# A transformer block with conditioning: the order of loads, saves and weight splits ahead of its first batch is changed

## The diff under test

The padding keys are loaded as ScalarE's second transfer and turned into rows first of all on GpSimd; the loads of x of batches 2 and 3 and of the first part of the second MLP weights are issued behind the padding rows and the first rows. q of batch 0 is saved by SyncE, k by ScalarE, and ScalarE loads its half of the rows before it rounds the projection weights. The transposes of the bias columns stand inside the modulation, whose "+1" is added in the same operation as the bias. The v weights are rounded by ScalarE and their low part is made by GpSimd, where VectorE did both. VectorE's scaling of the q weights comes behind the copy of the q and k bias rows.

```diff
                 eng.dma_start(stack[row:row + D, t].rearrange("d s m n -> d s (m n)").bitcast(F32),
                               src).then_inc(stack_loaded[t], 16)
 
+        def save_first(eng, t, x0, split):
+
+            eng.wait_ge(split, t + 1)
+            eng.dma_start(parts[0, x0:x0 + 2, t].rearrange("x d h n -> (d h) x n"),
+                          qk[:, x0:x0 + 2, t].bitcast(F32)).then_inc(first_saved[t], 16)
+
+        def load_first(eng, half):
+
+            for t in range(2):
+                eng.wait_ge(first_saved[t], 32)
+                load_rows(eng, 0, t, half)
+
         def heads_apart(w, c, half):
 
             return w[:, c, 0:2 * H].rearrange("p (t d h m) -> p t h m d", h=2, m=4, d=D)[:, :, half]
...
                 sp.dma_start(bias[:, t], attn_bias[t * P:(t + 1) * P, :]).then_inc(ld_bias, 16)
                 sp.dma_start(mask_raw[:, t], attn_mask[t * P:(t + 1) * P, :]).then_inc(ld_bias, 16)
             sp.dma_start(wproj_raw, w_proj.rearrange("(t p) n -> p t n", p=P)).then_inc(ld_proj, 16)
-            load_x(2)
-            load_x(3)
 
             def load_w2(n):
 
                 if n:
                     sp.wait_ge(w_split, 10 + n)
                 sp.dma_start(w2_raw, w_mlp2.rearrange("(t p) n -> p t n", p=P)[:, 2 * n:2 * n + 2]).then_inc(ld_w2, 16)
-
-            load_w2(0)
 
             sp.wait_ge(pad_rows_ready, 2)
             sp.dma_start(pad_scores, pad_rows[:, 1]).then_inc(pad_saved, 16)
...
                 sp.dma_start(parts[bass.ds(b, 1), x0:x0 + 2].rearrange("o x j d h n -> (o d h) (x j) n"),
                              qk[:, x0:x0 + 2].rearrange("p x j n -> p (x j) n").bitcast(F32)).then_inc(parts_saved, 16)
 
-            def load_half(b, t, halves=(0, 1)):
-
-                for half in halves:
+            def load_half(b, t):
+
+                for half in range(2):
                     load_rows(sp, b, t, half)
 
             def next_stack(b):
...
             sp.wait_ge(pad_saved, 16)
             place_pads(0, 0)
             place_pads(0, 1)
-            for j in range(2):
-                for x0, split in ((Q_LO, q_split), (K_HI, k_split)):
-                    sp.wait_ge(split, j + 1)
-                    sp.dma_start(parts[0, x0:x0 + 2, j].rearrange("x d h n -> (d h) x n"),
-                                 qk[:, x0:x0 + 2, j].bitcast(F32)).then_inc(first_saved[j], 16)
+            load_x(2)
             for t in range(2):
-                sp.wait_ge(first_saved[t], 32)
-                load_half(0, t, halves=(0,))
+                save_first(sp, t, Q_LO, q_split)
+            load_first(sp, 0)
+            load_x(3)
+            load_w2(0)
             load_x(4)
             next_stack(1)
             with sp.Fori(1, B - 4) as b:
...
                 pool.wait_ge(w_rounded, n + 1)
                 pool.tensor_tensor(lo, raw, hi.bitcast(F32), ALU.subtract).then_inc(w_split, 1)
 
+            pool.memset(pad_rows[:, 0], 1.0).then_inc(pad_rows_ready, 1)
+            pool.wait_ge(ld_pad, 16)
+            pool.tensor_scalar(pad_rows[:, 1], pad_keys[:], PAD_SCORE, None, ALU.mult).then_inc(pad_rows_ready, 1)
             rstd(0)
             for n, part in enumerate(halves_of_w):
                 pool.wait_ge(wqkv_rounded, n + 1)
                 pool.wait_ge(wq_scaled, 1)
                 pool.tensor_tensor(heads_apart(wqkv_lo, *part), heads_mixed(wqkv_raw, *part),
                                    heads_apart(wqkv_hi, *part).bitcast(F32), ALU.subtract).then_inc(wqkv_split, 1)
-            pool.memset(pad_rows[:, 0], 1.0).then_inc(pad_rows_ready, 1)
-            pool.wait_ge(ld_pad, 16)
-            pool.tensor_scalar(pad_rows[:, 1], pad_keys[:], PAD_SCORE, None, ALU.mult).then_inc(pad_rows_ready, 1)
             rstd(1)
+            pool.wait_ge(wqkv_rounded, 5)
+            v = slice(2 * H, 3 * H)
+            pool.tensor_tensor(wqkv_lo[:, :, v], wqkv_raw[:, :, v], wqkv_hi[:, :, v].bitcast(F32),
+                               ALU.subtract).then_inc(wqkv_split, 1)
             for n in range(8):
                 t, cols = n // 4, slice(H * (n % 4), H * (n % 4) + H)
                 split_weights(t, w1_raw[:, t, cols], w1_hi[:, t, cols], w1_lo[:, t, cols])
...
         @block.scalar
         def _(act):
             act.dma_start(cnd, cond).then_inc(ld_cond, 16)
+            act.dma_start(pad_keys[:], key_padding).then_inc(ld_pad, 16)
             for dst, src in ((qk_rows, b_qkv[0:2 * H]), (bias_rows[0:2], b_qkv[2 * H:3 * H]), (bias_rows[2:6], b_ss1),
                              (bias_rows[6:10], b_ss2), (bias_rows[10:18], b_mlp1)):
                 act.dma_start(dst, src.rearrange("(t p) -> t p", p=P)).then_inc(ld_rows, 16)
...
             act.activation(table_ready[:], minus_half[:, 0:1], ACT.Exp)
             act.wait_ge(cond_transposed, 1)
             act.activation(sigmoid_den[:], job_x[:, :, 0:B], ACT.Exp, scale=-1.0).then_inc(cond_exp, 1)
-            act.dma_start(pad_keys[:], key_padding).then_inc(ld_pad, 16)
 
             def normalize_x(i, b):
 
...
             for part in halves_of_w:
                 act.wait_ge(wq_scaled, 1)
                 act.activation(heads_apart(wqkv_hi, *part), heads_mixed(wqkv_raw, *part), ACT.Copy).then_inc(wqkv_rounded, 1)
+            act.activation(wqkv_hi[:, :, 2 * H:3 * H], wqkv_raw[:, :, 2 * H:3 * H], ACT.Copy).then_inc(wqkv_rounded, 1)
             act.dma_start(wss_raw[1], w_ss2.rearrange("(t p) n -> p t n", p=P)).then_inc(ld_wss2, 16)
             for row, src in ((b_proj_row, b_proj), (b_2_row, b_mlp2)):
                 act.dma_start(row[:], src.rearrange("(o n) -> o n", o=1).to_broadcast([P, H])).then_inc(ld_cols, 16)
...
                                bias=b_qkv_col[:, CT + t:CT + t + 1]).then_inc(k_rounded, 1)
                 if t == 0:
                     normalize_x(1, 1)
+            for t in range(2):
+                save_first(act, t, K_HI, k_split)
+            load_first(act, 1)
             act.wait_ge(ld_proj, 16)
             round_weights(wproj_raw, wproj_hi[:])
             evacuate_v(0, job_x, 0)
-            for t in range(2):
-                act.wait_ge(first_saved[t], 32)
-                load_rows(act, 0, t, 1)
             scale_high(1)
             act.wait_ge(consts_ready, 1)
             install_v(0, 0)
...
             dve.tensor_tensor(siluT[:], job_x[:, :, 0:B], sigmoid[:], ALU.mult).then_inc(siluT_ready, 1)
 
 
-            dve.wait_ge(ld_qkv, 16)
-            dve.tensor_scalar(wqkv_raw[:, :, 0:H], wqkv_raw[:, :, 0:H], SCALE, None, ALU.mult).then_inc(wq_scaled, 1)
             dve.wait_ge(ld_rows, 16 * 5)
             dve.tensor_copy(qk_rows_apart.rearrange("t (d h m) -> t m h d", d=D, h=2),
                             qk_rows.rearrange("t (m h d) -> t m h d", d=D, h=2)).then_inc(qk_rows_ready, 1)
-
-            def split_wv():
-                v = slice(2 * H, 3 * H)
-                dve.tensor_copy(wqkv_hi[:, :, v], wqkv_raw[:, :, v]).then_inc(wqkv_rounded, 1)
-                dve.wait_ge(wqkv_rounded, 5)
-                dve.tensor_tensor(wqkv_lo[:, :, v], wqkv_raw[:, :, v], wqkv_hi[:, :, v].bitcast(F32),
-                                  ALU.subtract).then_inc(wqkv_split, 1)
-
+            dve.wait_ge(ld_qkv, 16)
+            dve.tensor_scalar(wqkv_raw[:, :, 0:H], wqkv_raw[:, :, 0:H], SCALE, None, ALU.mult).then_inc(wq_scaled, 1)
             dve.wait_ge(cols_transposed, 1)
-            dve.tensor_copy(bias_cols[:], scores_ps[2][:, 0, 0:22]).then_inc(cols_ready, 1)
-            dve.wait_ge(cols_ready, 1)
-            dve.tensor_scalar(bias_cols[:, 0:2], bias_cols[:, 0:2], SCALE, None, ALU.mult).then_inc(bq_scaled, 1)
+            dve.tensor_copy(bias_cols[:, 2:22], scores_ps[2][:, 0, 2:22]).then_inc(cols_ready, 1)
+            dve.tensor_scalar(bias_cols[:, 0:2], scores_ps[2][:, 0, 0:2], SCALE, None, ALU.mult).then_inc(cols_ready, 1)
+            dve.wait_ge(cols_ready, 2)
 
             def add_mod_bias(layer):
 
                 dve.wait_ge(mod_products, layer + 1)
-                m = slice(4 * layer, 4 * layer + 4)
-                dve.tensor_tensor(mod[:, m], attn_ps[:, layer, 0:4 * B].rearrange("p (m b) -> p m b", b=B),
-                                  b_ss_col[:, m].unsqueeze(2).to_broadcast([P, 4, B]), ALU.add).then_inc(mod_sum, 1)
-                dve.wait_ge(mod_sum, layer + 1)
-                scales = mod[:, 4 * layer:4 * layer + CT]
-                dve.tensor_scalar(scales, scales, 1.0, None, ALU.add).then_inc(mod_ready, 1)
+                sums = attn_ps[:, layer, 0:4 * B].rearrange("p (m b) -> p m b", b=B)
+                for m, plus in ((slice(4 * layer, 4 * layer + CT), 1.0), (slice(4 * layer + CT, 4 * layer + 2 * CT), 0.0)):
+                    ps = sums[:, m.start - 4 * layer:m.stop - 4 * layer]
+                    dve.scalar_tensor_tensor(mod[:, m], ps, plus, b_ss_col[:, m].unsqueeze(2).to_broadcast([P, CT, B]),
+                                             ALU.add, ALU.add).then_inc(mod_ready, 1)
 
```

(27 more changed lines are left out.)

## What the kernel has to compute

```python
B, L, H = x.shape                     # 16, 256, 256; nh = 16 heads of hd = 16
def adaln(x, c, Wss, bss):            # layer norm, scaled and shifted by the condition
    h = (x - mean(x)) * rsqrt(var(x) + 1e-5)
    s, sh = split(silu(c) @ Wss + bss, 2)
    return (1.0 + s)[:, None, :] * h + sh[:, None, :]
h = adaln(x, cond, Wss1, bss1)
q, k, v = heads(h @ Wqkv + bqkv)
scores = q @ k.T / sqrt(hd) + attn_mask + attn_bias
scores = where(key_padding, big_neg, scores)
x = x + (softmax(scores) @ v) @ Wproj + bproj
h2 = adaln(x, cond, Wss2, bss2)
return x + gelu(h2 @ Wmlp1 + bmlp1) @ Wmlp2 + bmlp2
```

## Where the time went without the edit

| | |
|---|---|
| measured, median of 3 | 568.73 us |
| profiled execution: its own time | 571.02 us |
| profiled execution: span | 569.2 us |
| TensorE matmul busy | 534.3 us, 94% |
| VectorE busy | 426.0 us, 75% |
| GpSimd busy | 339.9 us, 60% |
| ScalarE busy | 310.4 us, 55% |

### Its profile

One profiled execution on the slowest core, in us unless ns is written; L12 is line 12 of the kernel. 1 busy time (PEld: TensorE's weight loads), 2 busy tenths in 40 slices (PEclk: granted clock), 3 DMA queues, 4 the chain that ended last, 5 costly groups with the idle time before them and its releaser, 6 DMA issues.

```text
span 569.2 us, 19499 instructions
## 1 busy us (share of the span) xinstructions
PE 534.3 (94%) x6408; PEld 471.2 (83%) x6408; DVE 426.0 (75%) x1638; ACT 310.4 (55%) x657; POOL 339.9 (60%) x347
## 2 busy tenths in 40 slices
PE   3689899999999999999999988899999999999998
PEld 3688778878787787887878767589999999999998
DVE  4546788998898989899899887547676567665763
ACT  4223686776777677777677775553224322343240
POOL 3617898898889889889889999722111211112100
PEclk9875999999999999999999998899999999999999
DMA  8494667776876876877687684000100001000001
GB/s 294 162 168 86 139 117 160 155 108 145 178 134 121 170 156 101 159 152 114 142 181 129 126 168 69 3 1 1 37 18 18 18 18 37 18 18 18 34 23 38
DMA packets 38891, 56.04 MB, mean 98 GB/s; under 512 B 4742, under 2 KB 31692, under 8 KB 38860
## 3 DMA queue, kind: packets, MB, share of 16 engines
q1 hardware_dynamic: 37904, 54.05, 46.0%
q10 hardware_dynamic: 956, 1.61, 1.3%
HBM read 34.63 MB, written 20.99 MB: 98 GB/s over the span
## 4 chain that ended last, share of the span: by engine, by line
PE 89%; DVE 5%; issue 3%; DMA 1%; ACT 0%; ACTq 0%; DVEq 0%; POOL 0%; POOLq 0%
PE trans_ps L1015 12%; PE attn_ps L1031 11%; PE scores_ps L999 11%; PE job_y L948 5%; PE attn_ps L948 5%; PE attn_ps L949 5%; PE attn_ps L950 5%; PE scores_ps L948 4%; PE scores_ps L950 4%; PE scores_ps L949 4%; PE job_y L949 4%; PE job_y L950 4%; PE job_y L957 3%; PE job_x L948 2%; PE job_x L950 2%
## 5 line engine op out<-in xcount | busy, mean ns | idle before, releaser
L345 POOL TENSOR_TENSOR shifted<-shifted,row_max 128x512 f32<-128x512 f32 x256 | 260.4, 1043 | 39.2 <-DVE row_max L769 39.1
L769 DVE CUSTOM_DVE_ANT_0 shifted<-scores_ps,bias 128x256 f32<-128x256 f32 x512 | 186.3, 420 | 42.7 <-PE scores_ps L999 39.0
L1015 PE MATMUL trans_ps<-ident,shifted 64*128 64x64 f32 x2048 | 89.3, 228 | 6.3 <-issue 4.8
L340 POOL TENSOR_TENSOR ln_rs<-ln_ve,minus_half 128x2 f32<-128x2 f32 x32 | 22.4, 701 | 118.7 <-DVE ln_ve L647 118.7
L1015 PEld LDWEIGHTS trans_ps<-ident,shifted 64*128 64x128 f32 x2048 | 80.9, 142 | 12.5 <-issue 12.2
L491 ACT ACTIVATE probs_t<-trans_ps 128x512 f32<-128x512 f32 x128 | 69.4, 597 | 33.8 <-PE trans_ps L1015 32.5
L491 ACT ACTIVATE more_probs<-trans_ps 128x512 f32<-128x512 f32 x128 | 69.6, 599 | 23.4 <-PE trans_ps L1015 23.3
L999 PE MATMUL scores_ps<-stack 49*128 49x256 f32 x512 | 66.3, 336 | 8.4 <-DVE row_max L769 7.1
L443 ACT ACTIVATE hT<-job_y,mod 128x256 f32<-128x256 f32 x32 | 16.3, 561 | 105.8 <-PE job_y L957 105.8
L948 PE MATMUL attn_ps<-w_hi,gelu_hi 128*128 128x256 f32 x240 | 68.3, 284 | 0.0
L949 PE MATMUL attn_ps<-w_lo,gelu_hi 128*128 128x256 f32 x240 | 67.0, 279 | 0.0
(11 more groups left out here) (170 smaller groups left out, 1260.7 us busy)
## 6 DMA issues: line engine op xcount, KB each, us to landing
stack<-qk_parts SPq DMA_DIRECT2D x186, 128.0 KB
qk_parts<-qk SPq DMA_DIRECT2D x30, 512.0 KB, 5.9
tokens<-in_x_dram SPq DMA_DIRECT2D x16, 256.0 KB, 5.0
out_dram<-result SPq DMA_DIRECT2D x15, 256.0 KB, 2.1
probs_t<-in_L_cond_Wmlp_dram SPq DMA_DIRECT2D x1, 1024.0 KB, 8.2
result<-in_L_cond_Wmlp_dram SPq DMA_DIRECT2D x4, 256.0 KB, 5.5
stack<-pad_scores SPq DMA_DIRECT2D x64, 4.0 KB
qk_parts<-qk SPq DMA_DIRECT2D x4, 256.0 KB, 2.6
```

What stands on the lines that cost most here:

```text
L340: pool.tensor_tensor(ln_rs[:], ln_ve[:], minus_half[:], ALU.pow).then_inc(ln_rstd, 1)
L345: pool.tensor_tensor(s, s, row_max[:, u, :].unsqueeze(2).to_broadcast([P, 2, S]), ALU.subtract).then_inc(shift_done, 1)
L769: dve.tensor_tensor_reduce(out=shifted[:, u % 8, qt], in0=scores_ps[SCORE_BANKS[u]][:, qt], in1=bias[:, qt], scale=1.0, scalar=-FLT_MAX, o ...
L1015: last = pe.transpose(trans_ps[half][:, k, (2 * kt + qt) * 64:(2 * kt + qt + 1) * 64], shifted[rows, 2 * (p % 4) + k, qt, kt * P:(kt + 1) ...
```

## Forecast, written ahead of the run

TensorE (94% busy) was taken as the bound, with only the start able to move. About 3 us gained there, not the 4.8 of the removed waits: 568.7 - 3.1 = 565.6 us, range 561.5 to 569.0.

## Measured

The edit saved 0.67% of the run time.

The changed kernel takes 566.91 us (median of 20 runs, 563.09 to 571.18), the kernel before, run beside it, 572.62 us (median of 20, 567.48 to 576.09). The ratio is 0.9933, with a 95% interval of 0.9907 to 0.9959: 3.8 us less, between 2.3 and 5.3. That is clear of noise and within 2%. Medians hold all runs, while ratios leave out executions that the record marks as slow. The two medians lie 5.7 us apart, more than this interval allows, and why is open; a later comparison of the same two gave 0.9931 (0.9894 to 0.9968), with medians 3.2 us apart. The text goes by the ratios.

The account below looks back on a forecast made before the run.

Parts of the forecast that it names:

- About 1.5 us leave the modulation.: Modulation, at the start: in-place bias scaling (0.88 us) and "+1" (0.90 us) go, PSUM operations take tenths; 1.5 us taken.
- The v weights are ready early, but this isn't the last wait.: v products: weights ready before TensorE asks, some 3 us more, but q of batch 1 waits last for something else.
- First save home near 23.9 us, row loads ended near 26.7, high half of h at 27.9.: ScalarE before q of batch 1: k split ends 21.7, issue 0.5, landing 2.6, six issues 2.79; 27.9 against 30.8 us.
- ScalarE stands still until both saves have landed: ScalarE's wait: a save 4 us late would delay evacuation, high half and lengthen TensorE's half-clock stretch, giving 570 us.

## Looking back

### Why the prediction was right, and where a step of it was not

The forecast was 565.6 us, 3.1 us less, by an earlier start of q of batch 1, the last prologue work of TensorE before the first scores. Measured are 566.91 us and a ratio of 0.9933 (0.9907 to 0.9959), 3.8 us less. The forecast started from 568.73 us, the measured kernel before stood at 572.62, so the gains are what to compare, 3.1 and 3.8.

**The main cause.** TensorE starts q of batch 1 2.94 us earlier, at 29.77 us instead of 32.71, and the first scores come at 34.98 us instead of 38.13; from there the order of its work is the old one. Two chains lead to that q: the saves of q and k with ScalarE's row loads, behind which ScalarE makes the high half of h; and the v weights, v products and bias products, behind which VectorE makes the low half. In the kernel before they would have allowed q at 32.71 and at 32.36 us, 0.35 us apart. Both went through the v products: ScalarE's row loads stood behind the evacuation of v and began at 27.87 us, 1.0 us after SyncE's loads of the same saves. From the kernel before:

```profile
26.87 2.77 SPq L208 DMA_DIRECT2D stack<-qk_parts  x6
27.86 0.60 ACT L460 ACTIVATE v_next<-job_x 128x512 f32<-128x512 f32 x1 [4.70 <-PE job_x L950]
```

With the saves and loads alone changed the kernel took 573.65 us, ratio 1.0029 (0.9993 to 1.0065), q at 34.11 us, behind bias products that ran at the half clock. With only the v weights put back it took 570.48 us, ratio 0.9990 (0.9950 to 1.0030), q at 30.78 us. With only the saves and loads put back q started at 31.89 us, but the ratio was 0.9943 (0.9905 to 0.9980). So the traces show both chains, and the shares of the single parts in the time stay open. Over all nine kernels measured the ratio goes with the start of the first scores: a straight line gives 0.9 us for each microsecond, and single kernels lie up to 2.4 us off it, about the half-width of their intervals.

**"About 1.5 us leave the modulation."** The mechanism is right, the size small by 0.4 us: the bias columns are scaled in 0.15 us and the modulation added in 0.29, both out of PSUM, and the first product of q starts at 14.49 us instead of 16.42, 1.93 us earlier. Of the 0.88 and 0.89 us that the two in-place operations took before, most was waiting beside GpSimd: with the modulation put back they took 0.17 and 0.18 us, when GpSimd was done. What the modulation alone is worth isn't shown: in that run the ratio was 0.9956 (0.9919 to 0.9994), and q of batch 1 started at 29.87 us, as in the changed kernel.

**"The v weights are ready early, but this isn't the last wait."** Ready they were: at 17.9 us, before TensorE came to them. That they didn't count was the faulty step. It is true of the changed kernel, where TensorE has the bias products done near 23.4 us and then waits 6.4 us for h. But the forecast looked at ScalarE alone: it didn't see that ScalarE's row loads themselves stood behind the v products, and it didn't follow these on to the bias products and VectorE, the second chain. Without the new split of the v weights this chain becomes the last, 2.3 us behind ScalarE: it allows q at 30.78 us (the bias products reach VectorE at 29.51, and 1.27 follow), ScalarE's at 28.52 (26.65 + 1.87).

**"First save home near 23.9 us, row loads ended near 26.7, high half of h at 27.9."** The last two came as said, at 26.85 and 27.91 us, by luck, as errors cancel. The sum itself is wrong: a last k split at 21.7, 0.5 us to issue and 2.6 to land make 24.8 us, not 23.9, and a gain of 2.0 us. Besides, the first pair of saves waits for the first k split, not the last; ScalarE's first save went out at 18.99 us already, and the pair was home by 22.06 us. But ScalarE's second save, issued at 21.13 us, landed only 4.4 us later (SyncE's second in 2.8) and held up the last three loads, so the six took 4.78 us, not 2.79. ScalarE's saves took 3.7 us to land in this trace and SyncE's 2.9, where all had taken 2.6 on one queue in the kernel before. The Trainium skill, "DMA: Bandwidth & Descriptors", section "Issuing engines are not separate DMA queues", says that transfers issued by different engines share the same 16 DMA engines, and that issuing from several saves only issue time; this trace agrees, as the second queue's saves landed no sooner. In a third trace of the changed kernel they took 2.4 us, so the landing varies from run to run.

**"ScalarE stands still until both saves have landed"** was the named risk. It was real: ScalarE stood 6.34 us. With the high half of h made ahead of the row loads instead, q of batch 1 started at 26.65 us and the kernel took 565.77 us, ratio 0.9894 (0.9845 to 0.9943); the interval overlaps the changed kernel's.

**The clock was left out of the sum.** In these traces TensorE is granted the full clock (1.00) or half of it (0.50). Twice one minus a run's mean granted clock, times its span, is the time it spent at the half clock. Over 161 runs of all kernels, those that the ratios use, with a constant for each kernel, a straight line gives 0.35 us of device time for each microsecond of it, and the rest scatters by 0.56 us. The kernel before averages 34.4 us of half clock (63 runs), the changed one 30.1 (32 runs). By this line 4.3 x 0.35 = 1.5 us of the 3.8 would have come with the clock, the rest with the waits. That split is an estimate from the line; with every run counted it is 2.0. Where the half clock lies matters: with TensorE kept busy while it waited for the v weights of the kernel before, the granted clock from 24 to 28 us was 1.00 instead of 0.59, and the ratio 0.9992 (0.9951 to 1.0034): no gain is shown, as q waited for ScalarE. With TensorE kept busy ahead of q of batch 1 in the changed kernel, q and k of batch 1 took 2.9 us to the first scores instead of 5.2, and the ratio was 0.9878 (0.9816 to 0.9940), which overlaps the changed kernel's.

What stays open: why the half clock between 45 and 80 us differs so between executions of one kernel (mean granted clock 0.76, 0.76 and 0.91 in three traces of the changed one). In the profiled execution that ran as long as the one before, the lead of 3.2 us at the first scores was spent there (1.4 us are left at 75 us) and in a second fall of the clock near 345 us (nothing is left at 350 us).

### What to carry to other kernels

Where an engine waits for two operands, work out the start that each chain alone would allow: here they lay 0.35 us apart, and the saves and loads changed alone gave a ratio of 1.0029, all together 0.9933 (all but the saves and loads gave 0.9943, though q of batch 1 came only 0.8 us earlier). ScalarE, which waited for saves and then issued loads, computed nothing for 6.34 us, so what the critical engine needs belongs ahead of such a wait. In these traces the half clock cost nothing in matmuls whose result a longer wait covered, and 2.3 us in q and k of batch 1, where nothing else waited. And a single trace can't settle a difference of half a per cent when runs of one kernel spread by 1.4%.

### What was not expected of the hardware

- TensorE runs at the half clock early in the prologue though the record of the granted clock shows 1.00 there. In the kernel before, matmuls of 256 columns follow each other every 0.21 us from 16.4 to 21.2 us, as they do at a granted 0.50 from 32.7 us on, and every 0.12 us when q of batch 1 runs at a granted 1.00 in the changed kernel with TensorE kept busy. The Trainium skill, "TensorE: Matmul & The Clock Gate", Part 1, states a start-to-start of exactly N / 1.2 GHz for a cold array, which is an estimated 0.213 us for 256 columns; the spacing agrees with that, the recorded 1.00 doesn't.
- A small in-place operation on VectorE waited for GpSimd. Scaling 128x2 elements in place took 0.88 us in the kernel before, 0.42 with TensorE kept busy there and 0.32 with the saves and loads alone changed, each time while GpSimd split weights, and each time it ended 0.02 to 0.03 us after the subtraction that GpSimd was in (12.84, 12.27 and 12.29 us). It took 0.17 us with the modulation put back, when GpSimd had ended at 12.47 us. Out of PSUM it took 0.15 us, also in the third trace of the changed kernel, where GpSimd was splitting weights (9.57 to 10.43 us, the operation at 9.80). The Trainium skill, "GPSIMD Engine Reference", section "Key points", says that GpSimd shares its SBUF interfaces with VectorE; these durations fit that.
